# Norms by chunk behind the first tile loop, low-rank products moved there, and constant products in TensorE's waits

**Trace summary.** One profiled execution on the slowest core, in us unless ns is written; L12 is line 12 of the kernel. 1 busy time (PEld: TensorE's weight loads), 2 busy tenths in 40 slices (PEclk: granted clock), 3 DMA queues, 4 the chain that ended last, 5 costly groups with the idle time before them and its releaser, 6 DMA issues. The chain is left out here.

```text
span 1367.6 us, 24042 instructions
## 1 busy us (share of the span) xinstructions
PE 994.0 (73%) x8398; PEld 706.4 (52%) x8398; DVE 792.1 (58%) x1670; ACT 579.3 (42%) x1685; POOL 622.0 (45%) x703
## 2 busy tenths in 40 slices
PE   4898885179999965645996399117967999984491
PEld 2566543067777752543665255104646777753250
DVE  3684625755555595694783555345855666644532
ACT  3454233254444533033552256113544666671260
POOL 4375253443333373032562144554883666660334
PEclk9898788589999956875996599657988999995596
DMA  9100112300000010000001122110000000000122
GB/s 326 49 2 13 32 50 57 110 1 1 2 1 2 1 18 0 27 15 0 1 2 32 73 64 66 49 28 1 2 1 1 2 1 2 1 2 1 48 67 71
DMA packets 36436, 41.85 MB, mean 31 GB/s; under 512 B 3448, under 2 KB 30464, under 8 KB 35504
## 3 DMA queue, kind: packets, MB, share of 16 engines
q1 hardware_dynamic: 31312, 28.84, 6.8%
q0 software_dynamic: 4864, 9.97, 3.2%
q10 hardware_dynamic: 144, 1.50, 0.3%
HBM read 30.34 MB, written 9.96 MB: 29 GB/s over the span
## 5 line engine op out<-in xcount | busy, mean ns | idle before, releaser
L1528 POOL DMA_INDIRECT oT_s<-token_rows,token_of x88 | 86.1, 978 | 171.1 <-POOLq L1263 93.0
L866 ACT ACTIVATE work<-bank 128x1024 f32<-128x1024 f32 x96 | 98.3, 1024 | 130.1 <-PE bank L690 130.1
L781 DVE TENSOR_REDUCE kv<-bank 128x8 f32<-128x1024 f32 x96 | 117.0, 1224 | 58.2 <-PE bank L681 58.2
L305 PE MATMUL bank<-small,xn 128*128 128x128 f32 x144 | 33.8, 410 | 130.6 <-DVE xn L263 53.6
L681 PE MATMUL bank<-kv,qT 32*128 32x512 f32 x384 | 113.7, 716 | 15.5 <-POOL kv L632 15.5
L2085 POOL TENSOR_TENSOR work<-work,tiny 128x512 f32<-128x512 f32 x64 | 66.5, 1041 | 123.8 <-DVE tiny L1991 123.6
L2536 ACT ACTIVATE work<-bank,tiny 128x128 f32<-128x128 f32 x256 | 91.9, 428 | 13.8 <-DVE tiny L2474 13.8
L305 PEld LDWEIGHTS bank<-small,xn 128*128 128x128 f32 x144 | 27.1, 218 | 135.5 <-DVE xn L1732 52.5
L640 POOL TENSOR_TENSOR kv<-kv,small 128x512 f32<-128x512 f32 x48 | 50.1, 1044 | 90.7 <-DVE kv L789 89.7
L2600 POOL TENSOR_TENSOR kv<-arena_b 128x640 f32<-128x640 f32 x32 | 48.7, 1544 | 73.2 <-DVE arena_b L2463 73.2
L690 PE MATMUL bank<-kv 32*128 32x256 f32 x512 | 77.4, 420 | 0.5 <-ACT work L866 0.5
(11 more groups left out here) (383 smaller groups left out, 2828.2 us busy)
## 6 DMA issues: line engine op xcount, KB each, us to landing
sorted_y<-kv SPq DMA_DIRECT2D x22, 256.0 KB, 2.3
arena_a<-in_l_w_dram SPq DMA_DIRECT2D x2, 1024.0 KB, 6.7
work<-in_l_rows_dram SPq DMA_DIRECT2D x1, 2048.0 KB, 8.9
small<-in_small_dram ACTq DMA_DIRECT2D x1, 1468.0 KB, 6.5
oT_s<-token_rows,token_of POOLq DMA_INDIRECT x88, 2.7
two_T<-in_ctxT_dram SPq DMA_DIRECT2D x1, 1024.0 KB, 11.4
arena_a<-in_l_gate_dram SPq DMA_DIRECT2D x1, 1024.0 KB, 9.1
arena_a<-in_l_up_dram SPq DMA_DIRECT2D x1, 1024.0 KB, 11.6
```

The costliest lines, as they stand in the source:

```text
L305: ins = pe.transpose(ps[bank][:, t * P:(t + 1) * P], src[:, c * TPC + t, :], ident[:])
L781: v.tensor_reduce(at, banks[:, 2 * h:2 * h + 2, :].rearrange("p g (j k) -> p g j k", j=4), AX_X, ALU.max, negate=True).then_inc(s_mx, 1)
L866: s.activation(prob[b % 2][:, h * 1024:(h + 1) * 1024], banks[:, 4:6, :].rearrange("p g k -> p (g k)"), ACT.Exp, scale=scale)\
L1528: g.indirect_dma_start(tile_in[:, j % GROUP, :], None, token_rows[layer], bass.IndirectOffsetOnAxis(ap=token_of[:, j:j + 1], axis=0))\
```

**Starting point.**

| what | value |
|---|---|
| median of 3 runs | 1371.23 us (1370.11 to 1374.36) |
| the profiled execution: its own time | 1369.45 us |
| its span in the trace | 1367.6 us |
| mean granted TensorE clock | 0.837 of full |
| busy PE / DVE / ACT / POOL | 994.0 / 792.1 / 579.3 / 622.0 us |

**Computes.**

```python
# layer 0 feed-forward: top-1 of 8 SwiGLU experts (after it, x = x + tanh(g) * y)
# layer 1 attention: 8 heads of 64, queries from x, keys from the context
xn = layernorm(ctx, ln_x_g, ln_x_b)
ln = layernorm(layernorm(x), ln_l_g, ln_l_b)   # outer pre-norm, then the block's own
# ... attention ...
return layernorm(out, ln_o_g, ln_o_b)
# layer 1 feed-forward, quantised: w (int8 grid, per axis) and activations (int16 grid, one scale)
hidden = gelu(x_sim @ W_in_sim + b_in)
out = quantize_a16(hidden) @ W_out_sim + b_out
# layer 2 feed-forward: top-2 of 8 experts, each weight with a low-rank part of rank 16
base = einsum('td,ehd->teh', xf, W)
low = einsum('ter,ehr->teh', einsum('td,erd->ter', xf, A), B)
return base + low + b
# layer 3: attention and a top-2 expert layer behind RMS norms
```

**Change tried.** The stage `l1_inputs` is gone. x is normed in `experts(0)`, chunk by chunk as gathered rows are added, with `bn_stats`/`bn_aggr`; the two norms in a row are one, its root taken of var * (1 + eps) + eps^2. The context's statistics are taken inside the tile loop. The low-rank products move from `l1_after` to behind the tile loop, and VectorE adds them from PSUM. The weights are quantised inside layer 1's attention, in ten steps. Layer 2's norm of x uses the same chunk helper. `busy` issues constant products (128 x 512, float32) whose result nobody reads. In layer 3 ScalarE takes over one product of rows, RMS roots are taken for four blocks at once, and three weight loads start later.

```diff
+        def busy(pe, n, bank):
+            for _ in range(n):
+                pe.matmul(ps[bank][:], ident, wsq[:, 0:4, :].rearrange("p n d -> p (n d)"), start=True, stop=True)
...
# l0_inputs, end: busy(pe, 3, 0).  l2_inputs: 6, 11, 7 inside, 3 at the end.
# attention16: 2 behind the first scores, 3 at the end.
# ffn_inputs (routing):
+                        busy(pe, 5, 2)                          # layer 3
+                    busy(pe, {0: 0, 2: 6, 3: 10}[layer], 2)
                     pe.wait_ge(s_m, 1)
...
                     for k in range(CHOICES[layer]):
+                        busy(pe, {0: 0, 2: 4, 3: 10}[layer], 2)
                         find_tokens(pe, TILES[layer], k, k == CHOICES[layer] - 1, s_seen, s_found)
...
# experts, TensorE
+                    busy(pe, {0: 2, 2: 6, 3: 4}[layer], 7)
                     run_steps(pe, step)
                     if layer == 0:
+                        pe.wait_ge(s_w["lora"], 16 * 6)
+                        for m in range(3):
+                            for e in range(E):
+                                u = (m * E + e) // 2
+                                if u >= 4 and e % 2 == 0:
+                                    pe.wait_ge(s_lora, u - 3)
...
                         for c in range(NC):
                             pe.wait_ge(s_cn, c + 1)
-                            transposes(pe, xn[:], c, c).then_inc(s_ct, 1)
+                            transposes(pe, ctx_rows, ctx_banks[c % 2], c).then_inc(s_ct, 1)
+                        for c in range(NC):
+                            pe.wait_ge(s_nx, c + 1)
+                            transposes(pe, normed, x_banks[c % 2], c).then_inc(s_nt, 1)
                     if layer == 2:
                         for c in range(NC):
+                            busy(pe, (32, 10, 8, 0)[c], 7)
                             pe.wait_ge(s_nx, c + 1)
...
+                        busy(pe, 5, 7)
# experts, VectorE
+                        if layer == 0 and j > 0:
+                            context_statistics(j - 1)
                     run_steps(v, step)
                     if layer == 0:
-                        norm_c.centre(v, ch, ctx_tok[:], xn[:])
-                        norm_c.variance(v, ch, 1e-5)
-                        quantise_weights(v, ch)
-                        norm_c.scale(v, ch, xn[:], xn[:], ready=s_cn)
+                        for b in range(NB):
+                            ins = v.tensor_scalar(ctx_rows[:, b, :], ctx_tok[:, b, :], ctx_moments[:, b, 0:1],
+                                                  ctx_rstd[:, 0, b:b + 1], ALU.subtract, ALU.mult)
...
+                        for u in range(3 * E // 2):
+                            v.wait_ge(s_prod, u + 1)
+                            v.tensor_tensor(lora_at(u), lora_at(u), ps[lora_banks[u % 4]][:], ALU.add).then_inc(s_lora, 1)
                     def norm_chunk(c):
+                        for b in range(c * TPC, (c + 1) * TPC):
+                            ch.add(v.bn_stats(block_stats[:, b % TPC, :], x[:, b, :]))
+                        ch.wait()
+                        for b in range(c * TPC, (c + 1) * TPC):
+                            ch.add(v.bn_aggr(moments[:, b, :], block_stats[:, b % TPC, :]))
+                        ch.wait()
...
+                        v.tensor_scalar(rstd[:, cols, 1], moments[:, cols, 1], times, plus, ALU.mult, ALU.add)\
+                            .then_inc(s_var, 1)
                     def scale_chunk(c):
+                        v.wait_ge(s_root, c + 1)
+                        for b in range(c * TPC, (c + 1) * TPC):
+                            ins = v.tensor_scalar(normed[:, b, :], x[:, b, :], moments[:, b, 0:1], rstd[:, b, 0:1],
+                                                  ALU.subtract, ALU.mult)
+                        ins.then_inc(s_nx, 1)
# per chunk, layer 0, behind the residual add:
+                                norm_chunk(c)
+                                if c:
+                                    scale_chunk(c - 1)
# attention_l1, VectorE
+                        if 3 <= i < 13:
+                            quantise_weights(v, weights, i - 3)
# l1_after: add_low_rank (POOL), the products (PE) and copy_low_rank (ACT) are gone
+                    busy(pe, 24, 5)
                     for c in range(NC):
                         pe.wait_ge(s_xn, c + 1)
                         transposes(pe, xn[:], c, c).then_inc(s_xt, 1)
+                    busy(pe, 5, 5)
# l1_hidden, end: busy(pe, 3, 7).  l1_output: 3 ahead, 3 at the end.
# the call
         experts(0, arena_a)
-        l1_inputs()
         attention_l1()
```

More of the change, by code:

```diff
@@ L398, in _ @@
                                   start=True, stop=True).then_inc(s_pr, 1)
+                    busy(pe, 3, 0)
                 @block.scalar
@@ L458, in _ @@
                     pe.wait_ge(s_kb, NC)
+                    busy(pe, 6, 3)
                     for c in range(NC):
@@ L465, in _ @@
                         project(4 + c, xT, "l2q", c).then_inc(s_q, 1)
+                    busy(pe, 11, 3)
                     pe.wait_ge(s_rows[1], 1)
@@ L469, in _ @@
                     pe.wait_ge(s_qb, NC)
+                    busy(pe, 7, 7)
                     for c in range(NC):
@@ L472, in _ @@
                         transposes(pe, rows_of[0], 4 + c, c).then_inc(s_t[0], 1)
+                    busy(pe, 3, 3)
                 @block.vector
@@ L642, in norm_rows @@
                     def norm_rows(b):
-                        mean, var, one = moments[:, b, 0:1], moments[:, b, 1:2], slice(b, b + 1)
+                        mean, var = moments[:, b, 0:1], moments[:, b, 1:2]
                         n = 1 if rms is None else 2
@@ L750, in step @@
                                 scores(0, 1)
+                                busy(pe, 2, pv_bank)
                             turn_maxima(i)
@@ L1462, in _, with quantise_weights @@
                                 .then_inc(s_xe, 1)
-        def quantise_weights(v, ch):
-            v.wait_ge(s_w["att"], 16 * 5)
-            for w in (winT, wout):
+        def quantise_weights(v, ch, i):
+            w = (winT, wout)[i // 5]
+            if i % 5 == 0:
                 ch.link(v.tensor_reduce(tiny[:, 48:52], w, AX_X, ALU.max, apply_absolute_value=True))
                 scales(v, ch, 48, 4, 127.0)
-                for g in range(4):
-                    quantise(v, ch, w[:, g, :], w[:, g, :], tiny[:, 52 + g:53 + g], tiny[:, 48 + g:49 + g],
-                             -128.0, 127.0)
+            else:
+                g = i % 5 - 1
+                quantise(v, ch, w[:, g, :], w[:, g, :], tiny[:, 52 + g:53 + g], tiny[:, 48 + g:49 + g], -128.0, 127.0)
         def experts(layer, arena):
@@ L1495, in experts @@
             s_bias, s_chain, s_done = sem("biased"), sem("vector_step"), sem("chunk_done")
+            normed, times, plus = {0: (v_tok, 1.0 + EPS, EPS * EPS), 2: (xn, 1.0, EPS), 3: (None, 0, 0)}[layer]
+            s_var, s_root, s_nx, s_nt = sem("chunk_variance"), sem("chunk_rstd"), sem("x_normed"), sem("x_turned")
             if layer == 0:
-                norm_c = Norm("l1_context", at=6)
-                s_cn, s_ct = sem("context_normed"), sem("context_turned")
+                s_cs, s_cm, s_cv, s_cr, s_cn, s_ct, s_ce = (
+                    sem("context_statistics"), sem("context_moments"), sem("context_variance"), sem("context_rstd"),
+                    sem("context_normed"), sem("context_turned"), sem("context_copied"))
+                s_prod, s_lora = sem("low_rank_products"), sem("low_rank_added")
+                ctx_rows = kT[:].rearrange("p (b d) -> p b d", b=NB)
+                lora_banks, ctx_banks, x_banks = (7, 0, 1, 2), (3, 4), (5, 6)
+                factors_a = [qT[32 * m:32 * m + 16, 1024:2048] for m in range(3)]
+                factors_b = [xT[32 * m:32 * m + 16, :] for m in range(3)]
+                lora_at = lambda u: arena_b[:, u // 4, u % 4 * 2:u % 4 * 2 + 2, :].rearrange("p e n -> p (e n)")
             if layer == 2:
-                norm_x = Norm("l3")
-                s_nx, s_nt, s_key = sem("x_normed"), sem("x_turned"), sem("second_keys")
+                s_key = sem("second_keys")
             tile_in = oT_s[:, 0:GROUP * P].rearrange("p (r d) -> p r d", r=GROUP)
@@ L1538, in _, with root @@
                     g.wait_ge(s_tokens[layer], 16)
+                    def root(c):
+                        cols = slice(c * TPC, (c + 1) * TPC)
+                        g.wait_ge(s_var, c + 1)
+                        g.tensor_tensor(rstd[:, cols, 0], rstd[:, cols, 1], stat[:, 5, cols], ALU.pow).then_inc(s_root, 1)
                     for j in range(nt):
                         fetch(j)
+                        if layer == 0 and j == GROUP - 1:
+                            g.memset(mask16[:, :, P:2 * P], 0.0)
+                        if layer == 0 and j == 2 * GROUP:
+                            g.wait_ge(s_w["att"], 16 * 5)
```

(94 more changed lines are left out.)

125 lines of the change are left out of this document (45 added, 80 removed).

**After the run.** New time over old: 0.9746, so faster.

| what | before | after |
|---|---|---|
| median | 1372.80 us (4 runs) | 1337.41 us (4 runs, 1334.47 to 1341.20) |
| ratio to the kernel before | | 0.9746, 95% interval 0.9711 to 0.9780 |
| span in the trace | 1367.6 us | 1332.7 us |
| mean granted TensorE clock | 0.837 | 0.927 |
| busy PE / DVE / ACT / POOL | 994.0 / 792.1 / 579.3 / 622.0 | 1136.7 / 779.5 / 567.7 / 578.5 us |

The kernel is 35.4 us faster; 44 us were forecast, with a range of 1306 to 1347 us. The trace after is of the fastest of the four runs (1334.47 us). Here is the 40-slice part of the page after. The constant products keep TensorE busy for 186.8 us; all other work on it takes 44.1 us less than before, as more of it runs at the high clock. PEclk has lost most of its 5s and 6s.

The account below looks back on a forecast made before the run. Both rewritten stage ends were taken as bound by a dependent VectorE chain behind the last gather, not throughput. Gains 19 + 9 + 18 + 2 less 4 make 44 us: 1371 - 44 = 1327 us, range 1306 to 1347.

Parts of the forecast that it names:

- The norms behind the first tile loop: Between first tile loop and next attention: the separate 27.7 us norm stage goes, chunk norms run under the gathers; gain 19 us.
- The forecast's own parts: Behind the first tile loop: 27.7 us separate stage, 10 us estimated for the last chunk's remainder, about 2 us lost by gathers.
- The stage behind layer 1's attention: There, without low-rank adds holding GpSimd, VectorE ends 5 us earlier and a tail of one copy remains; gain 9 us.
- The tail: End of the stage behind layer 1's attention: expected to be one copy, within that stage's 9 us gain.
- Constant products: 2 to 3 us at three tile loops, 1.5 at four attention starts, 5 in routing and quantised layer; 18 us.
- Three attention starts at 1.5 us each: Constant products should buy 1.5 us at each of four attention starts, within their 18 us.
- Losses: 4 us taken off for VectorE's extra work inside attention and constant products that run past their wait.
- The shorter norm behind layer 2's expert layer: The shorter norm behind the third layer's tile loop gives 2 us.
- The way to slower: Constant products never get the high clock: 50 behind third layer's loop take 103 us against 43; 1392 us; slower 0.04.

**Why the prediction was right, and where its terms were off.**

The kernel went from 1372.8 to 1337.4 us, a gain of 35.4 where 44 was forecast. The main cause has two parts of nearly equal size, which one run separates. With the constant products taken out and all else kept, the kernel takes 1353.1 us: the rewritten stages give 17.8 us and the constant products 15.7. (The sum is 1.9 short of 35.4, because the kernel before took 1370.9 us beside that run.)

- **The norms behind the first tile loop, forecast 19 us.** The mechanism was right: the stage of whole-tensor norms is gone, and from the last residual add to the attention's first product it is 6.3 us instead of 27.7, where the forecast estimated 10. The step that failed is that norming three chunks under the gathers costs only 2 us. From the first gather to the last add it is 3.9 us longer (29.3 against 25.3). The first chunk's norm stands behind twelve adds of low-rank products on VectorE, and the chunk's root stands in GpSimd's queue between the gathers, where GpSimd idles for 5.5 us. With the low-rank products left out, the gathers and what follows take 5.9 us less. A second loss had no term at all: the root of the context's variance, three fetches ahead of the end of the tile loop, left TensorE idle for 3.0 us, and the loop grew by 3.7 us; with that root behind the fetches, first fetch to first gather falls from 60.2 to 55.6 us. So 21.4 less 3.9 less 3.7, or 13.8 us, are left. The forecast's own parts (27.7 less 10 less 2) give 15.7 and not 19; the other 3.3 have no source but the quantising that moved away, and in the kernel before that ran while VectorE waited for the gathers (still 4.2 us ahead of the last add), so moving it had nothing to give there.
- **The stage behind layer 1's attention, forecast 9 us, measured 6.1.** VectorE's part came out as said: from its first operation to the last quantised chunk it went from 47.0 to 41.9 us, and the product of 2,048 elements from 3.23 to 2.29 us once GpSimd was idle. The tail did not, since five constant products at its end take 5.1 us, 4.3 of them behind the last useful operation, and hold the barrier. Without them the stage takes 43.8 us, which is 10.5 less than before.
- **Constant products, forecast 18 us less what overruns.** Net they gave 15.7. By the traces, stages of the run without them are longer by 3.2, 4.0 and 2.1 us in the attentions of layers 0, 2 and 3, 3.7 in layer 2's routing (2.0 against one other trace with constants), and 2.1 and 3.5 in the tile loops of layers 2 and 3. Three attention starts at 1.5 us each were thus priced too low. Layer 0's tile loop, priced at 2 to 3 us, and layer 1's attention show no gain beyond what traces of the same code differ by.
- **Losses, forecast 4 us.** Constant products that run past their wait cost 1.7 us in layer 0's inputs and 4.4 in the stage behind layer 1's attention. Part of the latter comes back: the next stage starts at the high clock and has its largest value 2.4 us sooner, but GpSimd's reduction was not ready for it, so that stage took 19.6 us to its barrier against 19.9 without constants. Quantising inside layer 1's attention costs at most 1.4 us (196.7 against 195.3, both without constants).
- **The shorter norm behind layer 2's expert layer, forecast 2 us,** came out: 151.2 to 149.3 us without constants, though no run changed it alone.
- **Not in the forecast at all.** Three loads of expert weights went into a short stage, and their issue alone takes 5.7 us of SyncE's queue ahead of its barrier; issued during layer 1's attention instead, the kernel takes 1330.8 us. With the low-rank adds gone, GpSimd's change between a reduction over partitions and ordinary operations begins only in the next stage and delays that stage's reduction; one operation moved gives 2.6 us. On the other side, layer 3's first attention is 3.4 us shorter without any constant product, which no term covered. The edit there hands one product of rows from GpSimd to ScalarE; that this is the cause was not tried alone.
- **The way to slower**, constants that never get the high clock, did not come about: in the wait behind layer 2's tile loop the first 32 take 27.6 us, 0.86 each, and all fifty take 44.9 us, so nearly all had the high clock. The price of that branch was loose: fifty at the low clock are 60 us more by themselves, which leaves 5 of its 65 us for the other 54 that it names, and 189 are issued in all.

Moving the loads, the context's root and the one GpSimd operation together gives 1325.9 us, near the 1327 of the forecast. That nearness is in part luck: the three side effects weigh 11.5 us and the forecast missed by 8.6, while too low a price for the attention starts and no price for layer 3's attention offset the low-rank adds in the gathers' way and the constant products that hold the barrier.

**What to carry to other kernels.**

Work put into a wait is paid for by whatever stands behind it in the same queue: look at each engine's queue in order, since one root between gathers, one operation behind a reduction or three load issues ahead of a barrier each cost 2.6 to 6 us here. Constant products ahead of a TensorE-bound stretch paid. At the end of the stage behind layer 1's attention five of them held the barrier for 4.4 us and could win back 2.4 at most, and that only where the next wait in the chain (here GpSimd's reduction) was ready sooner too. Price a moved DMA by its issue time too, and put it into a long stage. Before crediting a stage's difference to a change, look how much the same code differs between traces.

**What the hardware showed beyond the forecast.**

- GpSimd stands idle for 5.5 to 6.0 us before a reduction over partitions and for about 7 us (6.97, and 7.35 in the kernel before) between it and the next ordinary operation. No instruction is shown in either gap. The Trainium skill, "GPSIMD Engine Reference", section "2.1 Instruction dispatch", puts the first call of a freshly loaded kernel at about 6 us with nothing visible in the profile; the gap ahead of the reduction has that size, but no run here shows that it is such a load.
- The gap ahead of the reduction also costs in the stage behind layer 1's attention, before and after: the largest value is ready at 516.10 and 495.00, the reduction starts at 518.81 and 497.64. No run tried to take these 2.7 and 2.6 us away.
- The issue of a 1 MB expert weight on SyncE's queue has no fixed length: in the changed kernel the three loads hold it for 0.6, 3.1 and 1.7 us, in the kernel before all three for 2.2. The four attention weight loads ahead of them take 0.35 to 0.43 us each. What makes the difference is open.
- TensorE's clock is low behind stretches in which it waits. Without constant products TensorE is busy for 6.9 of the last 26 us ahead of layer 2's attention, and in the attention's first 20 us the granted clock is 0.57 of full (0.5 is 1.2 GHz); with them it is busy for 21.1 of 26.8 us, and the clock is 1.00 (2.4 GHz). The Trainium skill, "TensorE: Matmul & The Clock Gate", section "What's actually happening", says that the low rate is the default and activity releases it; the traces agree.
- The changed kernel's four runs spread over 6.7 us, those without constant products over 1.9, and those of the kernel before over 4.3. Whether the constants cause it was not tried. The traces put much of it into layer 0's routing (39.6 to 44.3 us), where no constant product stands.
